# A convolutional attention block on Trainium2: the row of w comes by a VectorE block transpose, and att times w is put off by one image

## The chip, the core and the metric

The kernel runs on one core of one Trainium2 chip, on a batch of 16 images. The metric is the device time of one execution in microseconds (us). The engines are called TensorE (PE in the rows; PEld is its weight load), VectorE (DVE), ScalarE (ACT), GpSimd (POOL) and SyncE (SP, which issues the DMAs).

## The reference, cut to what matters

```python
# x: (16, 256, 32, 32); 32 groups of 8 channels; 8 heads of 32 channels
x = x + attention(_gn(x))
x = x + depthwise_7x7(_gn(x)) + bias

def attention(x):
    p = W_qkv @ x + b_qkv                       # q = k = v = p, per image 256 x 1024
    att = softmax(p_h @ p_h.T * 1024 ** -0.5)   # per head 32 x 32
    return W_proj @ (att @ p_h) + b_proj
```

Since q, k and v are one tensor, the kernel never makes p. With G the Gram matrix of the centred image, the scores of a head are `Wq G Wq^T` plus a rank-one part `N * w w^T`. Here w, one number for each of the 256 channels, is the mean of p over the image (`W_qkv @ mu + b_qkv`). The product `att @ w`, called `aw`, goes into the means of the attention's output, from which the second normalisation is made at the end.

## The kernel before, in words

There are two stages. The first takes the images one by one, in some 18 us each; the second is the depthwise convolution on TensorE with banded weights, and is not touched. Every engine runs its own program, written by hand in the order in which its instructions stand; semaphores join them. Channels lie on the 128 partitions in two halves (`CH = 2`, index h), so a column such as `wcol` is 128 x 2. The first stage is a software pipeline: step i does the Gram matrix and the softmax of image i, the output product of image i - 1 (`x1`, L957), and the statistics, the normalisation and the transposes of image i + 1.

One step, as far as the change and the prediction touch it:

- TensorE: `columns` (L922, the product of the weights with mu), `gram_half` (L940), `x1`, four transposes (L981), `diag` times a matrix of ones (L985), `x1`, `gram` times the weights (L992), half an `x1`, the scores into the bank `SN` (L1002), `x1`, the first transposes of the next image (L889), half an `x1`, `att` times the projection (L1016), more transposes (L889), and a product into `SN` (L1025), whose end is the semaphore `n_done`.
- VectorE: on `n_done` it copies `nT` out of `SN` (L821, L822). Then come w itself (`w0`, L725; `wcol`, L737), the statistics of the next image (`bn_stats` L654 and the chain `group_stats`, L615 to L625, with L616 a two-input operation on 32 elements), the gathering of the Gram matrix (L749, L760), the bias of the scores (L782), `image_norm` (L630 to L649), `sum_squares` (L685), and the softmax: scores plus bias (L792), maximum, and, after ScalarE's exponential, the division (L798). Two `split_lo` (L701) follow, then `aw` (L809), and two more `split_lo`.
- ScalarE: `diagonal` (L539, which makes `diag` out of `wcol`), copies out of PSUM (L547, L521, L552, L555, L569), the normalisation of the next image (L495), the exponential (L561, each with a read of its accumulator), `split_hi` (L501), and the copy of `aw` into its column of `aw_all` (L574).
- GpSimd: the squares of a finished image (L424), a fold of them in three additions (L415), and a power for the statistics (L409, four elements a partition).

Before the change, w becomes a row by way of TensorE: ScalarE writes `wcol` onto the diagonals of two 128 x 128 blocks, TensorE multiplies a matrix of ones with them (every row of the result is w), and ScalarE copies that to `w_bc`, times N. The bias is then `w_bc * wcol + mask`, where `mask` is 0 inside a head and -1e30 outside:

```python
T.matmul(CW[:, C:2 * C], ones[:, :], diag[:, :, :].rearrange("p h c -> p (h c)"), start=True, stop=True)   # L985
ins = V.scalar_tensor_tensor(diag[:, h, :], w_bc[:, h * P:(h + 1) * P], wcol[:, h:h + 1],                  # L782
                             mask[:, :], ALU.mult, ALU.add)
ins = V.tensor_tensor_reduce(diag[:, h, :], att[:, h, :], w_bc[:, h * P:(h + 1) * P], 1.0, 0.0,            # L809
                             ALU.mult, ALU.add, aw[:, h:h + 1])
```

Of the kernel before, what the change touches and what calls it, by code (L numbers as in the profile page):

```python
# [26 lines left out]
ALU = mybir.AluOpType  # L27
# [92 lines left out]
def build(nc, x, wqT, wq, wpT, bq, bp, cbias, book, ident_d, mask_d, spread_d, edge_d, out):  # L120
    ctx = ExitStack()
    with ctx:
# [15 lines left out]
        ident, mask, ones = sb("ident", [P, P]), sb("mask", [P, P]), sb("ones", [P, P])  # L138
# [34 lines left out]
        w_bc = soft_room[:, 1, :]  # L173
        shifts = soft_room[:, :, :].rearrange("p u (c b) -> p u c b", b=B)
        diag = sb("diag", [P, CH, P])
# [75 lines left out]
        zt_done, gram_out, w_ready, w_out = sem("zt_done"), sem("gram_out"), sem("w_ready"), sem("w_out")  # L251
        cols_done, diag_ready, wbc_done, wbc_out = sem("cols_done"), sem("diag_ready"), sem("wbc_done"), sem("wbc_out")
# [49 lines left out]
        def _(sp):  # L302
# [6 lines left out]
            for dst, src in ((ident[:, :], ident_d), (wqT_sb, wqT.rearrange("(h p) c -> p h c", p=P)),  # L309
                             (mask[:, :], mask_d), (bq_sb, bq), (bp_sb, bp), (cb_sb, cbias),  # L310
                             (edge[:, :], edge_d),
                             (wpT_sb, wpT.rearrange("(h p) c -> p h c", p=P)),
                             (wq_sb, wq.rearrange("(h p) c -> p h c", p=P))):
                sp.dma_start(dst, src).then_inc(consts_loaded, 16)
# [173 lines left out]
        def _(act):  # L488
# [22 lines left out]
            def step(i, cycle, turn):  # L511
# [3 lines left out]

                def copy_out(j):
# [18 lines left out]
                def diagonal():  # L535

                    act.wait_ge(w_ready, i + 1)
                    for h in range(CH):
                        ins = nc.scalar.activation(diag[:, h, :], ident[:, :], ACT.Copy, scale=wcol[:, h:h + 1])  # L539
                    ins.then_inc(diag_ready, 1)  # L540

                if stage_b:
                    diagonal()
# [4 lines left out]
                if not stage_b:  # L548
                    diagonal()
                copy_out(0)  # L550
                act.wait_ge(wbc_done, i + 1)
                nc.scalar.activation(w_bc, CW[:, C:2 * C], ACT.Copy, scale=float(N)).then_inc(w_out, 1)  # L552
# [3 lines left out]
                if more:  # L556
                    normalise(i + 1, nxt, 0)
                    normalise(i + 1, nxt, 1)
                act.wait_ge(nmax_ready, i + 1)
# [13 lines left out]
                act.wait_ge(aw_ready, i + 1)  # L573
                nc.scalar.activation(aw_all[:, :, i], aw, ACT.Copy).then_inc(aw_kept, 1)  # L574
# [22 lines left out]
        def _(dve):  # L597
# [121 lines left out]
            def step(i, cycle, turn):  # L719
# [10 lines left out]
                if not stage_a:  # L730
                    V.scalar_tensor_tensor(beta[:, :, :], CW[:, 0:CH * B].rearrange("p (h b) -> p h b", h=CH), 1.0 / N,
                                           mean_bp[:, :, :], ALU.mult, ALU.add).then_inc(beta_ready, 1)
                if stage_a:
# [3 lines left out]
                    V.tensor_tensor(wcol, w0, bq_sb, ALU.add).then_inc(w_ready, 1)  # L737
                if only(i, B):
# [5 lines left out]
                def half_gram(h):  # L744
# [6 lines left out]
                    ins.then_inc(z_out, 1)  # L751

# [24 lines left out]
                if stage_a:  # L777

                    dve.wait_ge(w_out, i + 1)
                    soft.start(i)  # L780
                    for h in range(CH):
                        ins = V.scalar_tensor_tensor(diag[:, h, :], w_bc[:, h * P:(h + 1) * P], wcol[:, h:h + 1],  # L782
                                                     mask[:, :], ALU.mult, ALU.add)
                    ins.then_inc(wbc_out, 1)
# [4 lines left out]
                if stage_a:  # L789
                    dve.wait_ge(s_done, i + 1)  # L790
                    dve.wait_ge(wbc_out, i + 1)
                    soft.link(V.tensor_tensor(att, SN[:, 0:C].rearrange("p (h e) -> p h e", h=CH), diag[:, :, :], ALU.add))  # L792
# [6 lines left out]
                    ins.then_inc(att_ready, 1)  # L799
                if more:  # L800
                    split_lo(i + 1, 0)
                    split_lo(i + 1, 1)
                if stage_a:

                    dve.wait_ge(att_ready, i + 1)
                    if stage_b:
                        dve.wait_ge(aw_kept, i)
                    for h in range(CH):
                        ins = V.tensor_tensor_reduce(diag[:, h, :], att[:, h, :], w_bc[:, h * P:(h + 1) * P], 1.0, 0.0,  # L809
                                                     ALU.mult, ALU.add, aw[:, h:h + 1])  # L810
                    ins.then_inc(aw_ready, 1)
                    soft.end()
# [60 lines left out]
        def _(pe):  # L873
# [32 lines left out]
            def step(i, cycle, turn):  # L906
# [4 lines left out]
                def columns():  # L911

                    if stage_b:
                        pe.wait_ge(wbc_out, i)
# [64 lines left out]
                for m in range(CH):  # L979
# [4 lines left out]
                pe.wait_ge(diag_ready, i + 1)  # L984
                T.matmul(CW[:, C:2 * C], ones[:, :], diag[:, :, :].rearrange("p h c -> p (h c)"), start=True, stop=True)\  # L985
                    .then_inc(wbc_done, 1)
# [125 lines left out]
```

## Time and profile before

| | |
|---|---|
| median of 3 runs | 515.36 us (515.09 to 515.41) |
| profiled execution, its own time | 515.29 us |
| its span | 513.5 us |
| busy: TensorE, VectorE, ScalarE, GpSimd | 491.5, 419.9, 325.3, 204.6 us |
| granted clock of TensorE | 0.998 |

The span runs from the first instruction to the last; 1.8 us of the execution lie outside it. A line number such as L792 is a line of the kernel before. "Idle before" is the time for which an engine stood still ahead of an instruction, and the name behind the arrow is whoever ended that. Rows of an engine in order of time may overlap: the start of an instruction can lie before the end of the one ahead of it.

### The profile page before, as it was taken

Reading aid. Unit: us, or ns where it says so; the run is one execution under the profiler, and the core shown is the slowest. Engines: PE = TensorE matmul, PEld = TensorE weight load, DVE = VectorE, ACT = ScalarE, POOL = GpSimd, SP = SyncE. Lnnn points to the kernel's source line nnn. Section 1 sums busy time; section 2 is a strip of 40 time slices with the busy share of each in tenths; the row PEclk is TensorE's granted clock in tenths of the full one; section 3 lists DMA queues with packets and bytes.
Section 4 is the critical chain, followed back from the end, with each engine's and each line's share of the span. In section 5 each row is a group of like instructions: output and inputs, shape, how many; then the busy total and the mean of one; then the engine's idle time right before and its main releaser. Section 6 shows DMA issues by size and latency. Waiting matters only on the chain.

```text
span 513.5 us, 10846 instructions
## 1 busy us (share of the span) xinstructions
PE 491.5 (96%) x3498; PEld 431.8 (84%) x3498; DVE 419.9 (82%) x1132; ACT 325.3 (63%) x842; POOL 204.6 (40%) x113
## 2 busy tenths in 40 slices
PE   2899899999999999999999999999999999999995
PEld 2578678778877878878887778999999999999994
DVE  4876977877887787788778538599999999999995
ACT  1456267456556646745654736688888888878860
POOL 3101552553464265256336427624161433335220
PEclk9999999999999999999999999999999999999999
DMA  7732022022022102202000001125344371734336
GB/s 252 166 106 78 5 84 81 2 83 82 8 76 82 45 36 82 82 0 82 0 2 1 0 17 22 55 70 158 112 113 128 97 205 46 198 101 124 114 114 153
DMA packets 52805, 41.89 MB, mean 82 GB/s; under 512 B 12146, under 2 KB 46526, under 8 KB 52766
## 3 DMA queue, kind: packets, MB, share of 16 engines
q1 hardware_dynamic: 52780, 41.57, 28.1%
q8 instruction: 14, 0.23, 0.2%
q14 instruction: 11, 0.09, 0.1%
HBM read 24.63 MB, written 17.05 MB: 81 GB/s over the span
## 4 chain that ended last, share of the span: by engine, by line
PE 87%; DVE 4%; ACT 2%; DMA 2%; POOL 1%; issue 1%; SPq 1%; DVEq 0%; POOLq 0%
PE bank L957 20%; PE bank L1062 11%; PE bank L1064 10%; PE bank L1063 9%; PE bank L940 9%; PE bank L1025 6%; PE bank L889 5%; PE bank L992 5%; PE bank L1002 3%; PE bank L1016 3%; PE bank L902 2%; PE bank L981 1%; PE bank L985 1%; DVE yT L863 1%; ACT band L508 1%
## 5 line engine op out<-in xcount | busy, mean ns | idle before, releaser
L508 ACT ACTIVATE band<-bank,edge 128x192 f32<-128x192 f32 x488 | 153.7, 530 | 30.6 <-PE bank L1064 25.2
L468 POOL TENSOR_TENSOR yT<-yT,soft_room 128x2048 f32 (+3 forms) x20 | 66.4, 3327 | 103.8 <-DMA soft_room<-shift_rows 103.1
L1062 PE MATMUL bank<-yT,band 128*128 (+1 forms) x512 | 104.0, 285 | 0.2 <-DVE nt_room L861 0.2
L1064 PE MATMUL bank<-yT,band 128*128 (+1 forms) x512 | 99.0, 275 | 0.0
L424 POOL TENSOR_TENSOR band<-yT 128x2048 f32 (+1 forms) x14 | 50.4, 3600 | 116.3 <-ACT yT L521 116.3
L1063 PE MATMUL bank<-yT,band 128*128 (+1 forms) x512 | 95.6, 268 | 0.0
L957 PE MATMUL bank<-nt_room,band 128*128 128x256 f32 x352 | 84.6, 380 | 0.5 <-ACT yT L521 0.5
L863 DVE TENSOR_TENSOR yT<-yT,weights 128x512 f32 x64 | 82.5, 1290 | 0.0
L1062 PEld LDWEIGHTS bank<-yT,band 128*128 128x128 f32 x512 | 77.4, 191 | 1.9 <-issue 0.5
L1063 PEld LDWEIGHTS bank<-yT,band 128*128 128x128 f32 x512 | 77.8, 192 | 0.0
L1064 PEld LDWEIGHTS bank<-yT,band 128*128 128x128 f32 x512 | 77.8, 192 | 0.0
L957 PEld LDWEIGHTS bank<-nt_room,band 128*128 128x128 f32 x352 | 64.9, 190 | 9.0 <-ACT yT L521 0.9
L521 ACT ACTIVATE yT<-bank 128x512 f32 (+1 forms) x64 | 39.2, 646 | 42.7 <-PE bank L957 42.6
L415 POOL TENSOR_TENSOR band<-band 128x1024 f32<-128x1024 f32 (+2 forms) x42 | 57.0, 1357 | 3.3
L865 DVE TENSOR_TENSOR yT<-yT,nt_room 128x512 f32 x64 | 55.6, 870 | 2.2
L701 DVE SCALAR_TENSOR_TENSOR band<-bank,band 128x512 f16<-128x512 f32 x64 | 41.1, 685 | 15.2 <-ACT band L501 14.0
L940 PE MATMUL bank<-band 128*128 128x512 f16 (+1 forms) x256 | 51.7, 352 | 0.1
L861 DVE TENSOR_TENSOR nt_room<-bank,weights 128x512 f32<-128x512 f32 x64 | 43.8, 684 | 6.3 <-PE bank L1064 3.9
L940 PEld LDWEIGHTS bank<-band 128*128 128x128 f16 x256 | 23.4, 97 | 22.2 <-DVE band L701 1.8
L957 PE MATMUL bank<-nt_room,yT 128*128 128x256 f32 x160 | 38.5, 379 | 0.0
L501 ACT ACTIVATE band<-bank 128x512 f16<-128x512 f32 x64 | 34.6, 597 | 3.1 <-PE bank L889 3.1
L539 ACT ACTIVATE diag<-ident,columns_room 128x128 f32<-128x128 f32 x32 | 11.1, 394 | 37.0 <-DVE columns_room L737 37.0
(117 smaller groups left out, 726.5 us busy)
## 6 DMA issues: line engine op xcount, KB each, us to landing
out<-yT SPq DMA_DIRECT2D x15, 1024.0 KB, 5.7
yT<-in_x SPq DMA_DIRECT2D x10, 1024.0 KB, 5.4
band<-in_x SPq DMA_DIRECT2D x5, 1024.0 KB, 5.4
weights<-table_rows SPq DMA_DIRECT2D x16, 256.0 KB, 3.4
soft_room<-shift_rows SPq DMA_DIRECT2D x16, 128.0 KB, 6.0
band<-in_x SPq DMA_DIRECT2D x2, 512.0 KB, 4.5
out<-yT SPq DMA_DIRECT2D x2, 512.0 KB, 3.8
taps<-book_wide SPq DMA_DIRECT2D x12, 24.5 KB
```

What stands on the lines that cost most here:

```text
L415: ins = pool.tensor_tensor(sq[:, :, 0:half_rows], sq[:, :, 0:half_rows], sq[:, :, half_rows:2 * half_rows], ALU.add)
L424: pool.tensor_tensor(sq, own, own, ALU.mult).then_inc(squared, 1)
L468: return pool.tensor_tensor(own, own, shifts[:, u, chans, images].rearrange("p c b -> p b c").unsqueeze(3) .to_broadcast([P, images.stop - ...
L508: ins = nc.scalar.activation(dst, src, ACT.Copy, scale=keep)
L861: V.tensor_tensor(scaled[q % 2], CONV[q][:, :].rearrange("p (c b h) -> p b c h", b=B, h=HG), scale, ALU.mult)\
L863: V.tensor_tensor(own, own, shift, ALU.add).then_inc(add_link, 1)
L865: V.tensor_tensor(own, own, scaled[q % 2], ALU.add).then_inc(sum_ready, 1)
L940: ins = T.matmul(GRAM[h][:, h * P:2 * C], xcT[:, k, 0, h * P:(h + 1) * P], xcT[:, k, :, :].rearrange("p t c -> p (t c)")[:, h * P:2 * C], ...
L957: ins = T.matmul(X1[b][:, g * C:(g + 1) * C], xc[last][:, k, (2 * j + g) * P:(2 * j + g + 1) * P], nT[:, k, :], start=(k == 0), stop=(k == ...
L1062: T.matmul(dst[:, c, :, :], band[:, par, CB + ch, :], src, start=True, stop=False)
L1063: T.matmul(dst[:, c, :, 1:HG], band[:, par, 2 * CB + ch, :], src[:, :, 0:HG - 1], start=False, stop=False)
L1064: ins = T.matmul(dst[:, c, :, 0:HG - 1], band[:, par, ch, :], src[:, :, 1:HG], start=False, stop=True)
```

## The change

- VectorE makes the row of w itself. Behind `wcol` it transposes, in blocks of 32 x 32, `wcol` spread over 32 columns, so that each row of a head's block holds that head's 32 numbers (`w_rows`, kept for three images).
- The bias is written by four operations, one for each set of 32 partitions, into the blocks of the heads alone: `w_rows * N * wcol`. All else of `bias` holds -1e30, which is loaded once, in place of `mask`, by a DMA of twice the size.
- `diagonal`, the matmul with ones and the copy `w_bc` go, with their semaphores.
- `aw` of image i - 1 is made in step i, behind `sum_squares` and ahead of that step's softmax, by four products on 32 partitions each and one sum (`weigh_rows`); ScalarE's copy of it stands ahead of the exponential. The last image's follows its own softmax.
- N is left out of `aw` and so of `beta`, where 1 / N goes.

```diff
+                    dve.wait_ge(w_ready, i + 1)
+                    V.transpose(w_rows[:, turn, :, :], wcol.unsqueeze(2).to_broadcast([P, CH, HEAD])).then_inc(rows_ready, 1)
...
+                def weigh_rows(image, at):
+
+                    if not only(image, 0):
+                        dve.wait_ge(aw_kept, image)
+                    for p0 in range(0, P, HEAD):
+                        own = slice(p0, p0 + HEAD)
+                        ins = V.tensor_tensor(w_att[own, :, :], att[own, :, own], w_rows[own, at, :, :], ALU.mult)
+                    ins.then_inc(w_att_ready, 1)
+                    dve.wait_ge(w_att_ready, image + 1)
+                    V.tensor_reduce(aw, w_att, AX.X, ALU.add).then_inc(aw_ready, 1)
...
-                    dve.wait_ge(w_out, i + 1)
-                    soft.start(i)
-                    for h in range(CH):
-                        ins = V.scalar_tensor_tensor(diag[:, h, :], w_bc[:, h * P:(h + 1) * P], wcol[:, h:h + 1],
-                                                     mask[:, :], ALU.mult, ALU.add)
-                    ins.then_inc(wbc_out, 1)
+                    dve.wait_ge(rows_ready, i + 1)
+                    for p0 in range(0, P, HEAD):
+                        own = slice(p0, p0 + HEAD)
+                        ins = V.scalar_tensor_tensor(bias[own, :, own], w_rows[own, turn, :, :], float(N),
+                                                     wcol[own, :].unsqueeze(2).to_broadcast([HEAD, CH, HEAD]), ALU.mult, ALU.mult)
+                    ins.then_inc(bias_ready, 1)
...
                 if stage_a:
+                    if stage_b:
+                        weigh_rows(i - 1, (turn + 2) % 3)
                     dve.wait_ge(s_done, i + 1)
-                    dve.wait_ge(wbc_out, i + 1)
-                    soft.link(V.tensor_tensor(att, SN[:, 0:C].rearrange("p (h e) -> p h e", h=CH), diag[:, :, :], ALU.add))
+                    dve.wait_ge(bias_ready, i + 1)
+                    soft.start(i)
+                    soft.link(V.tensor_tensor(att, SN[:, 0:C].rearrange("p (h e) -> p h e", h=CH), bias[:, :, :], ALU.add))
...
-                    for h in range(CH):
-                        ins = V.tensor_tensor_reduce(diag[:, h, :], att[:, h, :], w_bc[:, h * P:(h + 1) * P], 1.0, 0.0,
-                                                     ALU.mult, ALU.add, aw[:, h:h + 1])
-                    ins.then_inc(aw_ready, 1)
...
-                pe.wait_ge(diag_ready, i + 1)
-                T.matmul(CW[:, C:2 * C], ones[:, :], diag[:, :, :].rearrange("p h c -> p (h c)"), start=True, stop=True)\
-                    .then_inc(wbc_done, 1)
...
-                        ins = nc.scalar.activation(diag[:, h, :], ident[:, :], ACT.Copy, scale=wcol[:, h:h + 1])
...
-                nc.scalar.activation(w_bc, CW[:, C:2 * C], ACT.Copy, scale=float(N)).then_inc(w_out, 1)
...
                     normalise(i + 1, nxt, 1)
+                if stage_b:
+                    keep_aw(i - 1)
                 act.wait_ge(nmax_ready, i + 1)
...
-                             (mask[:, :], mask_d), (bq_sb, bq), (bp_sb, bp), (cb_sb, cbias),
+                             (bias[:, :, :], mask_d.unsqueeze(1).to_broadcast([P, CH, P])), (bq_sb, bq), (bp_sb, bp), (cb_sb, cbias),
...
-                        pe.wait_ge(wbc_out, i)
+                        pe.wait_ge(w_ready, i)
```

How the instructions move. On VectorE, from w to the statistics of the next image, there stood before:

```order
L725 TENSOR_REDUCE columns_room<-bank 128x2
L737 TENSOR_TENSOR columns_room<-columns_room 128x2
L755 ISA
L654 BN_STATS bn<-yT 128x6 x3
L746 ISA
L749 SCALAR_TENSOR_TENSOR band<-bank,band 128x128 x2
L654 BN_STATS bn<-yT 128x6
```

and now (`columns_room` holds the columns, `soft_room` holds `att`, `w_rows` and `w_att`):

```order
L722 TENSOR_REDUCE columns_room<-bank 128x2
L734 TENSOR_TENSOR columns_room<-columns_room 128x2
L736 STREAM_TRANSPOSE soft_room<-columns_room 128x64
L765 ISA
L651 BN_STATS bn<-yT 128x6 x3
L745 ISA
L748 SCALAR_TENSOR_TENSOR band<-bank,band 128x128 x2
```

The transpose stands between `wcol` and the first statistics. Further on, VectorE came to the softmax, and from it to `aw`, like this before:

```order
L685 TENSOR_REDUCE squares<-band 128x4x4
L792 TENSOR_TENSOR soft_room<-bank,diag 128x256
L114 ISA
L793 TENSOR_REDUCE columns_room<-soft_room 128x2
L114 REGISTER_ALU
L794 TENSOR_SCALAR columns_room<-columns_room 128x2
L796 RECIPROCAL columns_room<-columns_room 128x2
L114 REGISTER_ALU
L798 TENSOR_SCALAR soft_room<-soft_room,columns_room 128x128 x2
L701 SCALAR_TENSOR_TENSOR band<-bank,band 128x2x256 x2
L809 ISA diag,columns_room<-soft_room 128x128
L809 ISA columns_room 128x1
```

and now:

```order
L682 TENSOR_REDUCE squares<-band 128x4x4
L758 TENSOR_TENSOR soft_room<-soft_room 32x64 x4
L761 TENSOR_REDUCE columns_room<-soft_room 128x2
L805 TENSOR_TENSOR soft_room<-bank,bias 128x256
L114 ISA
L806 TENSOR_REDUCE columns_room<-soft_room 128x2
L114 REGISTER_ALU
L807 TENSOR_SCALAR columns_room<-columns_room 128x2
L809 RECIPROCAL columns_room<-columns_room 128x2
L114 REGISTER_ALU
L811 TENSOR_SCALAR soft_room<-soft_room,columns_room 128x128 x2
L698 SCALAR_TENSOR_TENSOR band<-bank,band 128x2x256 x4
```

Five instructions for `aw` of the image before now stand between `sum_squares` and the scores (L805 in the changed kernel); the pair L809 behind the first two `split_lo` is gone. On TensorE one row goes, between the four transposes L981 (L988 now) and `x1`; before:

```order
L957 MATMUL bank<-nt_room,band 128x256 x4
L981 MATMUL bank<-ident,band 128x128 x4
L985 MATMUL bank<-diag,ones 128x256
L957 MATMUL bank<-nt_room,band 128x256 x4
L992 MATMUL bank<-weights,band 128x256 x4
```

and now:

```order
L964 MATMUL bank<-nt_room,band 128x256 x4
L988 MATMUL bank<-ident,band 128x128 x4
L964 MATMUL bank<-nt_room,band 128x256 x4
L996 MATMUL bank<-weights,band 128x256 x4
L964 MATMUL bank<-nt_room,band 128x256 x2
```

The product of `x1` follows the transposes at once.

## Rows read from the trace of the kernel before

**Rows 1.** The page: busy time by engine, and the chain that ended last.

```profile
PE 491.5 (96%) x3498; PEld 431.8 (84%) x3498; DVE 419.9 (82%) x1132; ACT 325.3 (63%) x842; POOL 204.6 (40%) x113
PE 87%; DVE 4%; ACT 2%; DMA 2%; POOL 1%; issue 1%; SPq 1%; DVEq 0%; POOLq 0%
```

**Rows 2.** Windows, image 8: us; busy of PE, PEld, DVE, ACT, POOL (instructions); clock; DMA.

```profile
163.86:182.10 18.24, 18.24 (x116) 14.98 (x114) 14.36 (x57) 10.65 (x22) 8.68 (x6) 1.00 0.19 57
```

**Rows 3.** Timeline of DVE, image 8: start, us, engine, line, operation, tiles, count, idle before.

```profile
163.86 0.29 DVE L821 COPY nt_room<-bank 128x128 f32<-128x128 f32 x1 [0.28 <-PE bank L1025]
...
164.97 0.16 DVE L737 TENSOR_TENSOR columns_room<-columns_room 128x2 f32<-128x2 f32 x1
...
168.84 0.43 DVE L616 SCALAR_TENSOR_TENSOR dev<-columns_room,stat_t 128x32 f32<-128x32 f32 x1
169.30 0.19 DVE L617 TENSOR_TENSOR dev<-dev 128x32 f32<-128x32 f32 x1
169.53 0.19 DVE L623 TENSOR_TENSOR dev<-dev,stat_t 128x32 f32<-128x32 f32 x1
...
170.66 0.60 DVE L782 SCALAR_TENSOR_TENSOR diag<-soft_room,columns_room,mask 128x128 f32<-128x128 f32 x2
171.28 0.18 DVE L630 TENSOR_SCALAR back<-columns_room 128x32 f32<-128x32 f32 x1
...
173.55 0.68 DVE L685 TENSOR_REDUCE squares<-band 128x128 f32 x2
175.09 0.42 DVE L792 TENSOR_TENSOR soft_room<-bank,diag 128x256 f32<-128x256 f32 x1 [0.86 <-PE bank L1002]
```

**Rows 4.** Lines: out<-in, shapes, count; busy us, mean ns; idle before.

```profile
L621 DVE STREAM_TRANSPOSE stat_t<-stat 128x64 f32<-128x64 f32 x16 | 3.9, 246 | 0.5
L782 DVE SCALAR_TENSOR_TENSOR diag<-soft_room,columns_room,mask 128x128 f32<-128x128 f32 x32 | 9.7, 344 | 0.2 <-ACT soft_room L552 0.2
```

**Rows 5.** Waits over the whole span: total us, times, longest us.

```profile
DVE soft_room L792 <- PE bank L1002: 16.2, 15, 3.7
```

**Rows 6.** Timeline of DVE: the same instruction in images 1 and 2.

```profile
45.80 0.42 DVE L792 TENSOR_TENSOR soft_room<-bank,diag 128x256 f32<-128x256 f32 x1 [1.83 <-PE bank L1002]
...
65.67 0.43 DVE L792 TENSOR_TENSOR soft_room<-bank,diag 128x256 f32<-128x256 f32 x1 [0.75 <-PE bank L1002]
```

**Rows 7.** Timeline of ACT, the softmax of image 7.

```profile
155.50 2.36 ACT L495 ACTIVATE yT<-yT,columns_room 128x1024 f32<-128x1024 f32 x2
...
158.28 0.19 ACT L561 ACTIVATION_READ_ACCUMULATOR soft_room<-soft_room,columns_room 128x1 f32 x1
158.37 0.39 ACT L561 ACTIVATE soft_room<-soft_room,columns_room 128x128 f32<-128x128 f32 x1
158.66 0.19 ACT L561 ACTIVATION_READ_ACCUMULATOR soft_room<-soft_room,columns_room 128x1 f32 x1
159.01 1.08 ACT L501 ACTIVATE band<-bank 128x512 f16<-128x512 f32 x2 [0.17 <-PE bank L889]
```

**Rows 8.** Timeline of PE, image 8.

```profile
169.15 0.60 PE L985 MATMUL bank<-diag,ones 128*128 128x256 f32 x2
169.59 1.89 PE L957 MATMUL bank<-nt_room,band 128*128 128x256 f32 x8
```

**Rows 9.** Timeline of POOL, image 8.

```profile
165.01 4.22 POOL L415 TENSOR_TENSOR band<-band 128x1024 f32<-128x1024 f32 x3
170.22 1.02 POOL L409 TENSOR_TENSOR columns_room<-columns_room 128x4 f32<-128x4 f32 x1 [0.99 <-DVE columns_room L625]
```

**Rows 10.** Timeline of DVE, behind the softmax of image 7.

```profile
162.30 1.29 DVE L701 SCALAR_TENSOR_TENSOR band<-bank,band 128x512 f16<-128x512 f32 x2 [0.95 <-ACT band L501]
```

**Rows 11.** DMA issues: out<-in, count, KB each, us to landing.

```profile
weights<-in_wq SPq DMA_DIRECT2D x1, 256.0 KB, 3.6
...
mask<-in_mask SPq DMA_DIRECT2D x1, 64.0 KB, 3.4
```

**Rows 12.** Timeline of POOL, then of DVE, at the start of image 2's step.

```profile
53.85 3.48 POOL L415 TENSOR_TENSOR band<-band 128x1024 f32<-128x1024 f32 x2
...
53.92 2.31 DVE L737 TENSOR_TENSOR columns_room<-columns_room 128x2 f32<-128x2 f32 x1
```

More of the change, by code:

```diff
@@ L137, in build @@
         taps = sb("taps", [PARTS * TAPS, SLOTS, C], BF16)
-        ident, mask, ones = sb("ident", [P, P]), sb("mask", [P, P]), sb("ones", [P, P])
+        ident, ones = sb("ident", [P, P]), sb("ones", [P, P])
         squares = sb("squares", [P, 4, C // CH // 32, CH, B])
@@ L172, in build @@
         att = halves(soft_room[:, 0, :])
-        w_bc = soft_room[:, 1, :]
+        w_rows = soft_room[:, 1, 0:3 * CH * HEAD].rearrange("p (t h e) -> p t h e", t=3, h=CH)
+        w_att = soft_room[:, 1, 3 * CH * HEAD:4 * CH * HEAD].rearrange("p (h e) -> p h e", h=CH)
         shifts = soft_room[:, :, :].rearrange("p u (c b) -> p u c b", b=B)
-        diag = sb("diag", [P, CH, P])
+        bias = sb("bias", [P, CH, P])
         bn = sb("bn", [P, CH, 2, 6])
@@ L250, in build @@
         gram_done, hl_out, z_out = sem("gram_done"), sem("hl_out"), sem("z_out")
-        zt_done, gram_out, w_ready, w_out = sem("zt_done"), sem("gram_out"), sem("w_ready"), sem("w_out")
-        cols_done, diag_ready, wbc_done, wbc_out = sem("cols_done"), sem("diag_ready"), sem("wbc_done"), sem("wbc_out")
+        zt_done, gram_out = sem("zt_done"), sem("gram_out")
+        w_ready, rows_ready, bias_ready = sem("w_ready"), sem("rows_ready"), sem("bias_ready")
+        w_att_ready = sem("w_att_ready")
+        cols_done = sem("cols_done")
         u_done, u_out, s_done = sem("u_done"), sem("u_out"), sem("s_done")
@@ L514, in step, with keep_aw @@
                 nxt = (turn + 1) % 3
+                def keep_aw(image):
+                    act.wait_ge(aw_ready, image + 1)
+                    nc.scalar.activation(aw_all[:, :, image], aw, ACT.Copy).then_inc(aw_kept, 1)
                 def copy_out(j):
@@ L533, in step @@
                     return
-                def diagonal():
-                    act.wait_ge(w_ready, i + 1)
-                    for h in range(CH):
-                        ins = nc.scalar.activation(diag[:, h, :], ident[:, :], ACT.Copy, scale=wcol[:, h:h + 1])
-                    ins.then_inc(diag_ready, 1)
-                if stage_b:
-                    diagonal()
                 for h in range(CH):
@@ L547, in step @@
                     nc.scalar.activation(z_sb[:, h, :], GRAM[h][:, C:2 * C], ACT.Copy, scale=SPLIT ** -2).then_inc(hl_out, 1)
-                if not stage_b:
-                    diagonal()
                 copy_out(0)
-                act.wait_ge(wbc_done, i + 1)
-                nc.scalar.activation(w_bc, CW[:, C:2 * C], ACT.Copy, scale=float(N)).then_inc(w_out, 1)
                 copy_out(1)
@@ L572, in step @@
                     split_hi(i + 1, 3)
-                act.wait_ge(aw_ready, i + 1)
-                nc.scalar.activation(aw_all[:, :, i], aw, ACT.Copy).then_inc(aw_kept, 1)
+                if only(i, B - 1):
+                    keep_aw(i)
                 if only(i, 3):
@@ L730, in step @@
                 if not stage_a:
-                    V.scalar_tensor_tensor(beta[:, :, :], CW[:, 0:CH * B].rearrange("p (h b) -> p h b", h=CH), 1.0 / N,
-                                           mean_bp[:, :, :], ALU.mult, ALU.add).then_inc(beta_ready, 1)
+                    V.tensor_tensor(beta[:, :, :], CW[:, 0:CH * B].rearrange("p (h b) -> p h b", h=CH), mean_bp[:, :, :],
+                                    ALU.add).then_inc(beta_ready, 1)
                 if stage_a:
@@ L799, in step @@
                     ins.then_inc(att_ready, 1)
+                    soft.end()
                 if more:
@@ L802, in step @@
                     split_lo(i + 1, 1)
-                if stage_a:
+                if only(i, B - 1):
                     dve.wait_ge(att_ready, i + 1)
-                    if stage_b:
-                        dve.wait_ge(aw_kept, i)
-                    for h in range(CH):
-                        ins = V.tensor_tensor_reduce(diag[:, h, :], att[:, h, :], w_bc[:, h * P:(h + 1) * P], 1.0, 0.0,
-                                                     ALU.mult, ALU.add, aw[:, h:h + 1])
-                    ins.then_inc(aw_ready, 1)
-                    soft.end()
+                    weigh_rows(i, turn)
                 if more:
```

## The prediction

> **What bounds the kernel now.** The page first: TensorE is busy for 96% of the span and makes 87% of the chain that ended last [rows 1]. In the windows one step of the first stage, cut where VectorE is handed the product of L1025, lasts 18.24 us, and TensorE is busy in all of it at the full clock, VectorE in 14.36 [rows 2]. So what TensorE is spared is time won, until another loop becomes as long as 18.24 us. There is one that is nearly so: product of L1025, VectorE's chain up to the softmax, ScalarE's exponential and copies, and L1025 again.
>
> Its slack is read from VectorE's and ScalarE's timelines. VectorE starts at 163.86 and works with hardly a gap until L685 ends, at 173.55 + 0.68 = 174.23; then it stands for 0.86 us, until TensorE's scores are there and L792 can start [rows 3]. Over the span that wait is 16.2 us in 15 times, 3.7 of it once, in image 15 [rows 5]; images 1 and 2 have 1.83 and 0.75 [rows 6]. That leaves 9.9 us for the twelve images 3 to 14, or **0.83 each**. An instruction that waits for nothing starts 0.08 before the end of the one ahead (two L782 of 0.344 take 0.60 [rows 3, 4]), so the room is 0.91. A second piece of slack lies on ScalarE. The second exponential starts 0.09 after the first read of the accumulator; L501 could therefore start at 158.66 + 0.09 = 158.75, but starts at 159.01, waiting for TensorE's transposes [rows 7]: 0.26. From there ScalarE works without a gap up to the copy that L1025 waits for. **The loop's slack is 0.91 + 0.26 = 1.17 us an image.**
>
> **The change part by part, for images 3 to 14.**
>
> *TensorE* loses L985: the next product starts 0.44 after it [rows 8]. If TensorE stayed the bound, 16 images would give 7.0 us.
>
> *The transpose* has the shape of L621, 246 ns [rows 4]. It waits for the instruction ahead, which costs 0.03 as from L617 to L623 [rows 3], and the next instruction starts between 0.08 before its end and 0.03 after it: the statistics start 0.28 to 0.38 later than behind the 0.16 of L737 less 0.08. I take 0.28. Most of this is hidden in a wait that is there already. L616 lasts 0.43, while L617, as large, takes 0.19 [rows 3]; L616 ends 0.04 behind the third L415 of GpSimd, at 165.01 + 4.22 = 169.23 [rows 9], which it waited for. Started at 169.12 it ends at 169.31 instead of 169.27, so 0.05 is left (0.13 with 0.38). If GpSimd were not there, the whole 0.28 would count.
>
> *The bias.* Two L782 go, four operations of 64 elements on 32 partitions come. By L617 with 32 elements (0.19) and L792 with 256 (0.42), one of 64 takes 0.23 [rows 3]. What the trace has no row for is how far such operations overlap, since every VectorE instruction of this stage works on partitions 0 to 127. Bounds: 0.14 from start to start (0.23 less the 0.08) and 0.26 (0.23 and the 0.03 of a semaphore). I take 0.23, no overlap: the nearest rows in size, L617 and L623, are spaced 0.23. The four end at 170.66 + 0.05 + 4 x 0.23 = 171.63, and L630 starts there instead of at 171.28 (today it starts 0.04 behind the power L409, 170.22 + 1.02): **+0.35** with the transpose's 0.05.
>
> The Trainium skill (VectorE: DVE Perf Modes, section Two Vector instructions with no wait between them) says that an instruction whose operands start in another set of 32 partitions than those ahead of it starts only when all earlier ones have finished. No run here shows that; by this rule the spacing would be the duration and the sum the one below, and by the overlap that the two L782 show it would be that of rival 1.
>
> *aw in front of the softmax.* Four products, 4 x 0.23, then 0.03, then a sum of 64 elements, also 0.23, whose successor L805 starts 0.08 before its end: **+1.10**. It replaces the two L809 behind `split_lo`; there VectorE waits 0.95 for ScalarE anyway [rows 10], so their going gives nothing. Queued behind the five are L805, the exponential and, through it, everything on ScalarE up to L1025.
>
> *ScalarE* is spared L539 and L552, which stood in waits: 0. Its copy of `aw` now precedes the exponential. The normalisation ends at 155.50 + 2.36 = 157.86 [rows 7]; the sum is done as L805 starts, over 1 us before the maximum that the exponential waits for, so the copy is hidden: 0. Without that cover its 0.2 would count in full. TensorE's `columns` wait for w instead of the bias, which is earlier: 0; dropping 1 / N from one instruction: 0.
>
> Together: 0.35 + 1.10 = 1.45 of new work against 1.17 of slack, so the loop becomes 0.28 longer than the 18.24 of today, and the 0.44 that TensorE is spared turns into waiting. **12 x 0.28 = +3.4.**
>
> **The other images.** Image 0: TensorE waits for VectorE there, 0. Image 1 has 1.83 + 0.08 + 0.26 = 2.17 of slack against 0.28 + 0.30 + 1.10 = 1.68 (no L415 beside it, so nothing of the transpose is hidden): TensorE's bound, less a later L760: -0.3. Image 2 has 0.75 + 0.08 + 0.26 = 1.09 against 1.68: +0.6. Image 15, with no statistics to make, keeps TensorE's gain: -0.44. The load of the mask doubles to 128 KB ahead of the first work; 192 KB more take 0.2 longer from issue to landing [rows 11], so 64 KB some 0.1 to 0.3: +0.2. These give +0.1, and the sum is +3.5. Against the profiled execution's own 515.29, which stands 0.07 under the median of the runs, the time is **518.8 us**.
>
> With the high ends (spacing 0.26, transpose 0.38) an image costs 0.52 + 1.19 - 1.17 = 0.54, and the total is 522. With 0.20 for the spacing it is about 515.5.
>
> **Rivals.**
>
> 1. *The eight small operations overlap as full ones do.* At 0.14 apart the bias hides behind L409 (+0.05) and `aw` costs 4 x 0.14 + 0.08 + 0.03 + 0.15 = 0.82. That is 0.87 against 1.17: the loop becomes 0.30 shorter, TensorE's gain is mostly kept, and 12 x 0.30 + 0.3 + 0.44 - 0.2 = 4.1 give **511.2**, faster. It decides at a spacing of about 0.19. For it: nothing but the partitions sets these operations apart from the overlapping L782. Against it: no row overlaps two different sets of partitions. Chance 0.17; 0.07 more for an in-between spacing, within a microsecond of today.
> 2. *The bias waits for the power.* L616, with two inputs in SBUF, waited for L415. If the bias did the same with L409, it would begin near 171.29 and end 0.4 later than taken: 12 x 0.4, **523.6**. Against it: L782 has two such inputs, starts 0.44 after L409 does, and takes its usual 344 ns (mean of 32) [rows 3, 4, 9]. The Trainium skill (SBUF — State Buffer, section Who interferes with whom) says that a VectorE instruction with two SBUF inputs contends with a GpSimd one that reads SBUF, and the one that starts first blocks the other; L616 agrees, L782 beside L409 does not. Chance 0.05.
> 3. *w meets the fold in every image.* L737 starts at 164.97, 0.04 before L415 [rows 3, 9]. In image 2 it started 0.07 after it, and took 2.31 instead of 0.16 [rows 12]. If the changed order brought L415 ahead by that 0.04, each image would pay 2.15, lose the 0.23 hidden in L616, and the 0.28: about **547**. Against it: both start a fixed time behind ScalarE's copies, which run without a gap in both kernels. Chance 0.03.
>
> **How the numbers follow.** The forecast has 0.68. A measurement tells about 0.2%, 1.03 us, from no change, so "same" is 514.3 to 516.4: the in-between case and the lowest end of the forecast's range, 0.07. Faster is rival 1 and a little of the in-between, 0.19; slower is the rest, 0.74. The range takes the forecast (515.5 to 522), the in-between case and rival 2, together 0.80: 514.0 to 524.0. Rivals 1 and 3 lie outside.
>
> **What would show it.** Right: L758 and L792 of the changed kernel spaced by about their own 0.23; no idle time left in front of L805; none in front of the first L504 (the old L501); TensorE idle for some 0.7 in each image ahead of L1020 (the old L1016), waiting for `att`; a step of about 18.5 us; L734 (the old L737) at 0.16. Wrong: spacings of 0.14 with a step near 17.9, the four of the bias stretched beside the power, or an L734 of over 2 us.

## The result and the profile after

The changed kernel takes **518.17 us** (median; 517.68 to 519.31), the kernel before 515.38 beside it: ratio 1.0053, interval 1.0041 to 1.0065. Its profiled execution takes 518.36, with a span of 516.6, 3.1 more than before. Line numbers of the changed kernel are its own: L736 is the transpose, L792 the bias, L758 and L761 are `aw`, L805 the scores, L504 the old L501, L529 the old L521, L566 the old L569, L1020 the old L1016, L1029 the old L1025.

The page, busy time and chain, against [rows 1]:

```profile
PE 491.0 (95%) x3466; PEld 424.7 (82%) x3466; DVE 431.4 (84%) x1196; ACT 307.3 (59%) x794; POOL 206.5 (40%) x113
PE 58%; DVE 27%; issue 6%; ACT 3%; DMA 2%; POOL 1%; SPq 1%; DVEq 0%; ACTq 0%; POOLq 0%
```

TensorE has less to do, but its share of the chain went from 87% to 58%, and VectorE's from 4% to 27%: the bound has passed to the loop through VectorE. The window of image 8, against [rows 2]:

```profile
165.18:183.54 18.36, 18.20 (x114) 14.43 (x111) 15.07 (x61) 9.49 (x19) 8.69 (x6) 1.00 0.19 57
```

The step takes 18.36 for 18.24, and TensorE, which was busy in all of it, is now idle for 0.16. VectorE's timeline of the same image, against [rows 3]:

```profile
166.49 0.24 DVE L736 STREAM_TRANSPOSE soft_room<-columns_room 128x64 f32<-128x64 f32 x1
166.66 1.84 DVE L651 BATCH_NORM_STATS2 bn<-band 128x6 f32<-128x512 f32 x3
...
170.41 0.29 DVE L613 SCALAR_TENSOR_TENSOR dev<-columns_room,stat_t 128x32 f32<-128x32 f32 x1
...
172.08 0.89 DVE L792 SCALAR_TENSOR_TENSOR bias<-soft_room,columns_room 32x64 f32<-32x64 f32 x4
173.00 0.18 DVE L627 TENSOR_SCALAR back<-columns_room 128x32 f32<-128x32 f32 x1
...
175.87 0.90 DVE L758 TENSOR_TENSOR soft_room<-soft_room 32x64 f32<-32x64 f32 x4
176.79 0.22 DVE L761 TENSOR_REDUCE columns_room<-soft_room 128x2 f32<-128x64 f32 x1
176.93 0.41 DVE L805 TENSOR_TENSOR soft_room<-bank,bias 128x256 f32<-128x256 f32 x1
```

Four small operations take 0.89 or 0.90, one behind the other. L613 still waits for GpSimd's fold, but ends 0.29 after its start and not 0.43, which hides most of the transpose; 0.11 of it is left, counted from the copy of `nT`, and not the predicted 0.05, as the fold too ends 0.11 later. L805 follows L761 with no idle time; it starts 176.93 - 165.18 = 11.75 behind the first copy of `nT`, where L792 started at 175.09 - 163.86 = 11.23: **0.52 later** (the prediction's 1.45 - 0.91 gives 0.54).

The waits of the whole span (total, times, longest):

```profile
PEld bank L1020 <- DVE soft_room L811: 8.6, 15, 0.7
...
ACT aw_all L522 <- DVE columns_room L761: 2.9, 2, 2.7
...
DVE soft_room L805 <- PE bank L1006: 2.0, 1, 2.0
...
ACT band L504 <- PE bank L896: 1.6, 1, 1.6
```

TensorE's weight loads wait for `att` ahead of L1020, 0.57 on average (8.6 by 15), where the prediction had some 0.7; its matmul rows show 0.17 of that in image 8. The 16.2 us ahead of the scores [rows 5] are down to 2.0, the one wait of image 15. The second line is new and was not forecast: once, ScalarE waits 2.7 us for `aw`.

For the bookkeeping a step is cut at the starts of the first copy of `nT` (L821, now L828), and image 15 is taken with the tail up to the first convolution matmul:

| profiled executions, us | before | after | difference | forecast |
|---|---|---|---|---|
| up to the product of image 0 | 34.58 | 35.21 | +0.64 | +0.2 |
| image 1 | 18.23 | 17.83 | -0.40 | -0.3 |
| image 2 | 19.88 | 20.25 | +0.38 | +0.6 |
| images 3 to 14 | 218.83 | 220.32 | +1.49 | +3.4 |
| image 15 and tail | 28.83 | 29.69 | +0.86 | -0.44 |
| convolution | 193.14 | 193.24 | +0.10 | 0 |

The sum, 3.07, is near the forecast's 3.5, but it is put together otherwise: images 3 to 14 cost less than half of their term, and image 15 with the tail came out 1.3 above its own.

### Where the 0.28 became 0.12

ScalarE's timeline in image 8, behind the softmax, after:

```profile
178.04 0.40 ACT L558 ACTIVATE soft_room<-soft_room,columns_room 128x128 f32<-128x128 f32 x1 [0.70 <-DVE columns_room L807]
...
178.82 1.06 ACT L504 ACTIVATE band<-bank 128x512 f16<-128x512 f32 x2
179.78 1.15 ACT L529 ACTIVATE yT<-bank 128x512 f32 x2
180.86 0.60 ACT L566 ACTIVATE band<-bank 128x512 f32<-128x512 f32 x1
```

and before, ScalarE and then TensorE:

```profile
176.20 0.40 ACT L561 ACTIVATE soft_room<-soft_room,columns_room 128x128 f32<-128x128 f32 x1
...
177.25 1.08 ACT L501 ACTIVATE band<-bank 128x512 f16<-128x512 f32 x2 [0.17 <-PE bank L889]
178.22 1.17 ACT L521 ACTIVATE yT<-bank 128x512 f32 x2
179.42 0.60 ACT L569 ACTIVATE band<-bank 128x512 f32<-128x512 f32 x1
```

```profile
178.35 1.03 PE L1016 MATMUL bank<-weights,soft_room 128*128 128x256 f32 x4
```

Counted from the copy of `nT` (165.18 and 163.86), the exponential is 0.52 later; L504, which no longer waits, 13.64 for 13.39, is 0.25 later, so the 0.26 of slack was there; L566, 15.68 for 15.56, is 0.12 later, and so is the next step. Another 0.12 went at L566. Before, L569 started 0.03 *behind* the end of L521 (178.22 + 1.17 = 179.39), though an operation that waits for nothing starts some 0.07 ahead of it, as L566 does now (179.78 + 1.15 = 180.93). It waited for TensorE's L1016, which ended at 179.38. That is a third place of slack, 0.03 + 0.07 = 0.1 wide, with no idle time of 0.1 to show it. The loop's slack was 1.27, and 1.45 of work against it leaves 0.18; measured were 0.12 in image 8 and 0.125 on average (1.49 by 12), the rest being one or two hundredths in each of the three places.

Image 8 is close to the mean, but the steps of images 3 to 14 run from 18.21 to 18.47, where before all took 18.23 or 18.24. L805 comes 11.60 to 11.86 behind the copy of `nT` (11.74 in the mean, 0.52 later than before). The gain at the first L504 is 0.26 to 0.28 in all twelve, and that at L566 is there in all but image 5, where L566 again starts 1.19 behind L529 and not 1.08. The scatter arises for the most part in VectorE's small operations between L627 and L758; its cause stays open.

### The tail

The last image has no next one, and its `aw` stands behind its own softmax. VectorE, GpSimd, ScalarE and TensorE there, in the changed kernel:

```profile
307.15 4.24 DVE L758 TENSOR_TENSOR soft_room<-soft_room 32x64 f32<-32x64 f32 x4
...
307.71 3.60 POOL L457 TENSOR_TENSOR band<-yT 128x2048 f32<-128x2048 f32 x1 [8.61 <-ACT yT L529]
...
311.43 0.22 DVE L761 TENSOR_REDUCE columns_room<-soft_room 128x2 f32<-128x64 f32 x1
...
311.68 0.21 ACT L522 ACTIVATE aw_all<-columns_room 128x2 f32<-128x2 f32 x1 [2.74 <-DVE columns_room L761]
...
312.03 1.04 PE L936 MATMUL bank<-aw_all,weights 128*128 128x16 f32 x8 [1.04 <-ACT aw_all L522]
```

Four products that take 0.90 elsewhere take 4.24. The square L457 begins 0.56 after the first of them, when three have begun; the fourth alone takes 3.55 (elsewhere 0.216) and ends at 311.39, just behind the square (311.31). This is L737 of image 2 [rows 12] over again, and L734 there takes 2.30 in the changed kernel too. The Trainium skill (SBUF — State Buffer, section Who interferes with whom) has the rule, two SBUF inputs on VectorE against a GpSimd operation that reads SBUF; here the trace agrees, while the four L792 beside the power (0.89 in all) again do not show it.

### The profile page after: what moved, and what is told of

The parts are those of the page before. It is cut to its first block, busy times and chain, and to the rows that moved or that the text cites. A ratio compares the mean times of both kernels' runs of the same rounds, so it can differ in the third digit from the quotient of the medians.

```text
span 516.6 us, 10784 instructions
## 1 busy us (share of the span) xinstructions
PE 491.0 (95%) x3466; PEld 424.7 (82%) x3466; DVE 431.4 (84%) x1196; ACT 307.3 (59%) x794; POOL 206.5 (40%) x113
## 4 chain that ended last, share of the span: by engine, by line
PE 58%; DVE 27%; issue 6%; ACT 3%; DMA 2%; POOL 1%; SPq 1%; DVEq 0%; ACTq 0%; POOLq 0%
PE bank L1066 11%; PE bank L1068 10%; PE bank L1067 9%; PE bank L964 6%; PE bank L1029 5%; DVE bn L651 4%; PE bank L896 3%; PE bank L1020 3%; PE bank L947 2%; DVE soft_room L758 2%; PE bank L909 2%; PE bank L996 2%; DVE bias L792 2%; ACT soft_room L558 2%; DVE band L748 1%
## 5 line engine op out<-in xcount | busy, mean ns | idle before, releaser
L471 POOL TENSOR_TENSOR yT<-yT,soft_room 128x2048 f32 (+3 forms) x20 | 68.4, 3429 | 100.1 <-DMA soft_room<-shift_rows 99.3
L870 DVE TENSOR_TENSOR yT<-yT,weights 128x512 f32 x64 | 75.2, 1175 | 0.0
L529 ACT ACTIVATE yT<-bank 128x512 f32 (+1 forms) x64 | 39.0, 640 | 47.4 <-PE bank L964 47.3
L872 DVE TENSOR_TENSOR yT<-yT,nt_room 128x512 f32 x64 | 59.3, 927 | 2.2
L546 ACT ACTIVATE band<-bank 128x256 f32<-128x256 f32 x32 | 12.3, 383 | 63.7 <-PE bank L947 63.7
L504 ACT ACTIVATE band<-bank 128x512 f16<-128x512 f32 x64 | 34.2, 590 | 1.7 <-PE bank L896 1.6
```

The source lines that it names most:

```text
L471: return pool.tensor_tensor(own, own, shifts[:, u, chans, images].rearrange("p c b -> p b c").unsqueeze(3) .to_broadcast([P, images.stop - ...
L870: V.tensor_tensor(own, own, shift, ALU.add).then_inc(add_link, 1)
L872: V.tensor_tensor(own, own, scaled[q % 2], ALU.add).then_inc(sum_ready, 1)
```

## The experiments

Step and tail are cut as above, out of each profiled execution; ratios are to the kernel before, with 95% intervals.

| kernel | median, us | ratio | image 2 | mean of 3 to 14 | 15 and tail |
|---|---|---|---|---|---|
| before | 515.4 | 1 | 19.88 | 18.24 | 28.83 |
| changed | 518.17 | 1.0053 (1.0041 to 1.0065) | 20.25 | 18.36 | 29.69 |
| no_products | 510.97 | 0.9912 (0.9897 to 0.9927) | 19.98 | 17.83 | 28.42 |
| same_rows | 510.09 | 0.9894 (0.9879 to 0.9909) | 19.97 | 17.84 | 28.40 |
| twice | 534.55 | 1.0359 (1.0343 to 1.0375) | 19.12 | 19.29 | 35.36 |
| pool_waits | 516.09 | 1.0008 (0.9999 to 1.0017) | 18.31 | 18.37 | 29.56 |
| aw_own | 557.92 | 1.0835 (1.0808 to 1.0862) | 20.38 | 21.24 | 28.44 |
| full_bias | 514.54 | 0.9986 (0.9976 to 0.9995) | 19.97 | 18.10 | 29.69 |
| aw_in_gap_fold | 514.65 | 0.9988 (0.9978 to 0.9998) | 18.03 | 17.83 | 35.40 |
| full_both | 509.77 | 0.9902 (0.9889 to 0.9916) | 19.97 | 17.85 | 28.46 |
| full_both_fold | 508.47 | 0.9864 (0.9849 to 0.9879) | 18.02 | 17.85 | 28.46 |
| before_no_ones | 509.71 | 0.9895 (0.9880 to 0.9910) | 19.72 | 17.82 | 28.41 |
| before_fold | 514.10 | 0.9969 (0.9958 to 0.9980) | 18.24 | 18.24 | 28.84 |

The kernel before, measured again beside each of them, took 515.2 to 515.8. The profiled execution of `full_both_fold` took 512.21, 3.7 over its median, and 3.4 of that lie in its convolution (196.6 for 193.2 in `full_both`), so its steps can be read. Line numbers shift by a few from kernel to kernel; the tiles tell which operation a row is.

**no_products**

```diff
-                    for p0 in range(0, P, HEAD):
-                        own = slice(p0, p0 + HEAD)
-                        ins = V.tensor_tensor(w_att[own, :, :], att[own, :, own], w_rows[own, at, :, :], ALU.mult)
...
-                    V.tensor_reduce(aw, w_att, AX.X, ALU.add).then_inc(aw_ready, 1)
+                    V.tensor_reduce(aw, w_rows[:, at, :, :], AX.X, ALU.add).then_inc(aw_ready, 1)
```

> The changed kernel without the four products of att with w (left out; the sum that follows reads w's rows instead, so aw is not what the reference needs). Theory (the loop product - VectorE - softmax - ScalarE - product is the bound of images 3 to 14): the step there loses 4 x 0.22 = 0.90 of loop, falls under TensorE's own 17.80 and stops there, 18.36 - 17.80 = 0.56 less an image, 6.7 in all; image 2 some 0.8 less; the last image's products no longer stand behind GpSimd's square, 1.3 less: 509.4 us, and TensorE waits no more ahead of L1020. Rival (the products lie beside other work, and the time went elsewhere, to TensorE's clock or its new order): steps stay at 18.36, only the tail's 1.3 goes: 516.9.

The steps stop at 17.83 (17.80 expected), and the tail loses 1.27. The time is 1.6 over the expected one. Image 2 lost only 0.3 and not 0.8, as its fold holds it and not the products, which is 0.5 of that; the steps make 0.4, and the convolution of this execution took 0.7 longer (194.0).

**same_rows**

```diff
-                        ins = V.tensor_tensor(w_att[own, :, :], att[own, :, own], w_rows[own, at, :, :], ALU.mult)
+                        ins = V.tensor_tensor(spare[low, p0 // HEAD, :, :], att[low, :, own], w_rows[low, at, :, :], ALU.mult)
```

(`low` is partitions 0 to 31; the bias likewise.)

> The changed kernel with all eight small operations on partitions 0 to 31, each with a destination of its own (the bias and aw are then wrong for the other heads; sizes and counts are those of the changed kernel). Theory (an operation on another set of 32 partitions waits for the end of the one ahead): starts now lie 0.14 to 0.15 apart, each four is 0.25 to 0.3 shorter, the loop falls to TensorE's 17.80, 12 x 0.56 = 6.7 and image 2's 0.5 go: 511.0 us. Rival (operations of 64 elements are spaced by their own duration on any partitions): spacing 0.22, 518.2 us.

VectorE's timeline of this kernel, image 8:

```profile
168.13 0.61 DVE L793 SCALAR_TENSOR_TENSOR bias<-soft_room,columns_room 32x64 f32<-32x64 f32 x4
...
171.60 0.61 DVE L759 TENSOR_TENSOR spare<-soft_room 32x64 f32<-32x64 f32 x4
```

The same four take 0.61 for 0.90: start to start 0.135 (median) in place of 0.227, and 0.206 long in place of 0.217. The four of the bias differ from those of the changed kernel in their partitions alone. **It is the set of partitions, and nothing else, that makes the eight wait for one another**, and the sign of the change hangs on it: this is rival 1's world, and its 511.2 comes out as 510.1, with steps of 17.84. The Trainium skill's rule that the prediction weighed (VectorE: DVE Perf Modes, section Two Vector instructions with no wait between them) has an operation that starts in another set of 32 partitions wait until all earlier ones have finished. The traces of both kernels agree: on four sets the spacing is no shorter than the duration, on one set it is. The tail gains as well: four at 0.135 have all begun before the square.

**twice**

```diff
+                    for p0 in range(0, P, HEAD):
+                        own = slice(p0, p0 + HEAD)
+                        ins = V.tensor_tensor(spare[own, :, :], att[own, :, own], w_rows[own, at, :, :], ALU.mult)
```

> The changed kernel with the four products of aw made a second time, into a place that nothing reads. Theory (VectorE ahead of the softmax has no slack left): 4 x 0.22 = 0.90 more in each of images 2 to 14, 11.7, in image 1 some 0.4 (0.5 of slack is left there), none in image 15 (TensorE is late there), 0.9 in the tail: 531 us. Rival (part of it still lies in slack, or the bound is elsewhere): below 525 us.

The mean step grows by 0.93 for 0.90 of work, so in images 3 to 14 nothing of the products is hidden. The time is 3.5 over the expected one. The tail, where the second four are held as well (3.10), takes 5.7 more in place of 0.9; against that, image 2 is 1.1 shorter in place of 0.9 longer, as its L735 starts at 55.03, 0.04 ahead of the fold (55.07), and takes 0.16.

**pool_waits**

```diff
+            pool.wait_ge(aw_ready, B)
             own = yT[:, B - 2, :, :]
...
+                if first:
+                    pool.wait_ge(w_ready, 3)
                 fold(i, (squared, i + 1))
```

> The changed kernel with two waits more on GpSimd: the square of image 14 waits until the last aw is made, and the first fold of image 0's squares (in image 2's step) until w is made. Theory: the last products take 0.9 and not 4.2, the first convolution starts 1.0 to 1.3 sooner (GpSimd's own squares start 0.7 later); L734 of image 2 takes 0.16 and not over 2, and that step falls from 20.25 to about 18.4: 518.2 - 1.2 - 1.9 = 515.1 us. Rival (the tail is bound by GpSimd's squares, which now come later; image 2 is long for another reason): 518.2 us or up to 0.7 more.

Half of it holds: image 2 goes to 18.31. The tail gains 0.13 and not 1.2, and the time is 1.0 over the expected one. VectorE and GpSimd there:

```profile
304.53 0.90 DVE L761 TENSOR_TENSOR soft_room<-soft_room 32x64 f32<-32x64 f32 x4
...
310.00 1.95 DVE L616 SCALAR_TENSOR_TENSOR dev<-columns_room,stat_t 128x32 f32<-128x32 f32 x1
```

```profile
305.85 3.60 POOL L460 TENSOR_TENSOR band<-yT 128x2048 f32<-128x2048 f32 x1 [9.40 <-DVE columns_room L764]
309.53 2.37 POOL L462 TENSOR_TENSOR band<-band 128x1024 f32<-128x1024 f32 x1
```

The products are back at 0.90, but GpSimd's fold, moved back, now holds L616, the next VectorE operation with two inputs in SBUF, for 1.95 (0.19 in the changed kernel's tail). The block was handed on, not removed.

**aw_own**

```diff
-                        weigh_rows(i - 1, (turn + 2) % 3)
...
-                if only(i, B - 1):
+                if stage_a:
                     dve.wait_ge(att_ready, i + 1)
                     weigh_rows(i, turn)
```

(ScalarE's copy of `aw` goes back with it, behind its last `split_hi`.)

> The changed kernel with aw made for its own image again, behind the first two L698, where the kernel before had it; the bias stays as changed. If place alone mattered, VectorE's idle time there (1.14) would hide the 1.1 of work, the loop would fall under TensorE's 17.83, and the time would be that of the kernel without products, 511 us. Theory (a product with two inputs in SBUF stands still once GpSimd's square L427 has begun): the four run from 15.6 to 16.5 behind the nT copy, the square begins at 15.9, so the last two or three wait for its end at 19.5, and the next L698 and L828 behind them come some 2.5 later: steps of 20.5, about 545 us.

The steps take 21.23, and the time is 13 over the expected 545. VectorE and GpSimd in one step:

```profile
199.87 4.21 DVE L755 TENSOR_TENSOR soft_room<-soft_room 32x64 f32<-32x64 f32 x4
204.10 0.22 DVE L758 TENSOR_REDUCE columns_room<-soft_room 128x2 f32<-128x64 f32 x1
...
206.53 1.02 DVE L731 TENSOR_TENSOR columns_room<-columns_room 128x2 f32<-128x2 f32 x1
```

```profile
200.34 3.64 POOL L427 TENSOR_TENSOR band<-yT 128x2048 f32 x1 [7.91 <-ACT yT L529]
```

The four are held in every image as in the tail, and L731, which makes `wcol`, meets the fold besides (1.02 for 0.16), which was not expected and is about what the steps have over the expected 20.5. Image 1 is longer still (22.66): there the four are held by the fold too, and take 6.48. Four products have no room where the old pair stood, so long as the square begins there.

**full_bias**, **full_both**, **full_both_fold**: w's row is spread over the four blocks by a stride of 0, which needs no operation on a single set of partitions; `full_both` does it for `aw` too, where `att` is 0 outside the heads' blocks.

```diff
+                    for h in range(CH):
+                        ins = V.scalar_tensor_tensor(halves4(bias, h), w_wide(turn, h), wcol[:, h:h + 1], mask4, ALU.mult, ALU.add)
...
+                        ins = V.tensor_tensor_reduce(halves4(gram[:, :, 0:P], h), halves4(att, h), w_wide(at, h), 1.0, 0.0,
+                                                     ALU.mult, ALU.add, aw[:, h:h + 1])
```

> The changed kernel with the bias made by two operations on all 128 partitions (the rows of w spread over the four blocks by a stride of 0, the mask added as in the kernel before; w is scaled by 32 so that N needs no operation); aw as changed. Theory: two overlapping operations take 0.60 and four that do not 0.90, the loop is 0.30 shorter in images 2 to 14, steps of 18.06, and 518.2 - 13 x 0.30 = 514.3 us. Rival (the bias lies beside the power L412 and costs nothing): 518.2 us.

> The changed kernel with bias and aw on all 128 partitions in two operations each, without the wait of the fold. Theory: images 1 and 3 to 15 run at TensorE's 17.83, image 2 keeps its fold (19.9 to 20.0), the tail keeps its 1.3: 508.5 + 1.9 = 510.4 us, 4.8 below the kernel before. Rival (the wait of the fold did more than image 2's step): above 511 us.

> The bias by two full operations, and aw, still put off ahead of the softmax, by two multiply-and-sum operations on all 128 partitions (att is 0 outside the heads' blocks); the fold of image 0 waits for w. Theory: the bias costs 0.60 for 0.90, aw 0.5 to 0.6 for 1.07, the loop is 0.8 shorter than 18.36 and falls under TensorE's 17.83; the last image's two start before GpSimd's square does, so the tail keeps its 1.3: 511.0 - 2.1 = 508.9 us. Rival (the operations that sum wait for each other, or aw is still too long): steps up to 18.1, 512 us; or the last pair still meets the square: 510.2 us.

`full_bias` takes 0.26 from the mean step (0.30 expected). VectorE in `full_both`, and its window of image 8:

```profile
168.22 0.60 DVE L801 SCALAR_TENSOR_TENSOR bias<-soft_room,columns_room,mask 128x128 f32<-128x128 f32 x2
...
171.71 0.28 DVE L768 CUSTOM_DVE_ANT_1 band<-soft_room 128x128 f32<-128x128 f32 x1
...
171.92 0.29 DVE L768 CUSTOM_DVE_ANT_1 band<-soft_room 128x128 f32<-128x128 f32 x1
...
172.29 0.42 DVE L813 TENSOR_TENSOR soft_room<-bank,bias 128x256 f32<-128x256 f32 x1
```

```profile
161.41:179.25 17.84, 17.84 (x115) 14.52 (x112) 14.35 (x58) 9.58 (x19) 8.70 (x6) 1.00 0.19 59
```

`aw` costs 172.29 - 171.71 = 0.58 for 1.06, TensorE has no idle time left, and the two products of the tail begin before the square, so that the tail, too, takes 28.46 for 29.69. `full_both_fold`, with the wait of the fold besides, takes 508.47 us and **beats both kernels**; before_fold, below, is the fair one to hold it against.

**aw_in_gap_fold**

```diff
-                        weigh_rows(i - 1, (turn + 2) % 3)
...
                     V.tensor_scalar(nmax, smax, -SCALE, None, ALU.mult).then_inc(nmax_ready, 1)
+                    if stage_b:
+                        weigh_rows(i - 1, (turn + 2) % 3)
```

> The changed kernel with the scores in a tile of their own, so that att lives on: the four products of aw stand in VectorE's wait for the exponential, their sum behind the first two L698, with ScalarE's copy behind it; and the fold of image 0 waits for w. Theory: the products are the same eight of 0.22, but 4 x 0.22 = 0.90 fits in the 0.95 of that wait; the loop falls under TensorE's 17.83 in every image, image 2 too, and only the last image's products still meet the square (1.3): 511 - 2.1 + 1.3 = 510.2 us. Rival (the products delay the reciprocal behind them, or ScalarE's exponential): 0.1 to 0.5 an image more, 512 to 517.

The eight narrow operations are the same, and with the products in VectorE's wait for the exponential the steps are TensorE's 17.83. The time is 4.4 over the expected one, and the cause is the tail (35.40 for 29.69). VectorE and GpSimd there:

```profile
300.86 5.14 DVE L761 TENSOR_TENSOR soft_room<-soft_room 32x64 f32<-32x64 f32 x4 [1.89 <-ACT aw_all L525]
```

```profile
299.43 3.60 POOL L460 TENSOR_TENSOR band<-yT 128x2048 f32<-128x2048 f32 x1 [8.71 <-ACT yT L532]
303.11 2.35 POOL L462 TENSOR_TENSOR band<-band 128x1024 f32<-128x1024 f32 x1
```

The last products wait for ScalarE's copy of the `aw` before, begin 1.43 after the square, and are held by the fold as well.

**before_no_ones** and **before_fold**

```diff
-                T.matmul(CW[:, C:2 * C], ones[:, :], diag[:, :, :].rearrange("p h c -> p (h c)"), start=True, stop=True)\
-                    .then_inc(wbc_done, 1)
...
+                if first:
+                    pool.wait_ge(w_ready, 3)
```

(the first two lines in one kernel, the last two in the other)

> The kernel before without the matmul with ones (left out; ScalarE copies a weight row into w_bc in its place, so the bias and aw are not what the reference needs); all else of the old path stands. Theory (TensorE bounds the kernel before, so what it is spared is won whole): steps of 17.83 in place of 18.24 in all images but 0 and 2: 515.2 - 14 x 0.41 = 509.5 us. Rival (another loop stands right behind TensorE even in the kernel before): part of it, 511 to 514 us.

> The kernel before with GpSimd's fold of image 0 waiting for w, and nothing else. Theory (L737 with two inputs in SBUF stands still behind a fold that started 0.07 ahead of it): the step of image 2 falls from 19.88 to TensorE's 18.24, and the time to 515.2 - 1.6 = 513.6 us. Rival (that step is long for another reason): 515.2 us.

The steps came as expected, 17.83 and, for image 2, 18.24; the times are 0.2 and 0.5 over. TensorE did bound the kernel before, by a step of 18.24, and 0.41 of the 0.44 that L985 stood for is won. Image 2's 1.64 was the fold alone; so of the 6.9 us of `full_both_fold`, 1.3 are a gain that the kernel before could have had too, and 5.6 (514.10 to 508.47) come from making w's row on VectorE. That is what leaving the matmul with ones out altogether gave as well (515.35 to 509.71): nothing of TensorE's gain is lost.

## Why the prediction was right or wrong

- **TensorE as the bound, and what it is spared**: right (before_no_ones).
- **The spacing of the eight, 0.23**: right (0.227), and with it the step on which the sign hung; same_rows shows that overlap would have given the forecast of rival 1. The pair of rows chosen as nearest, L617 and L623, gave the right number for another reason: L623 waits for L617. That was luck. (The lower bound, 0.23 less 0.08, is 0.15 and not 0.14.)
- **The transpose hidden in L616's wait, no idle time ahead of L805 or L504**: right, but for 0.11 of the transpose left in place of 0.05.
- **"From there ScalarE works without a gap up to the copy that L1025 waits for"**: wrong. The copy itself waited 0.1 for L1016. The term of images 3 to 14, +0.28 each, was mis-sized, for the most part by it: +0.125, 1.5 in all for 3.4. Image 2's came out at 0.38 for 0.6.
- **Image 15, "keeps TensorE's gain: -0.44"**: the failed step. The gain is there (28.41 for 28.83 in before_no_ones), but the products of the last `aw` meet GpSimd's square, which costs 29.69 - 28.42 = 1.27. The prediction had the block in rival 3, for `wcol`, and did not ask it of the five instructions that the change puts anew beside a square.
- **The load of the mask, +0.2**: it cannot be told from the scatter at the start. Up to the first Gram matmul the profiled executions scatter from 16.1 to 17.3, with means of 16.7 over the six kernels with the small mask and 16.75 over the seven with the large one. The +0.64 of the table lies within this scatter. Most of it is the warm-up, which began earlier and took longer (after, then before):

```profile
9.85 5.06 PE L886 MATMUL bank<-ones 128*128 128x128 f32 x22 [9.85 <-DMA weights<-in_wq]
```

```profile
10.19 4.18 PE L879 MATMUL bank<-ones 128*128 128x128 f32 x22 [10.19 <-DMA weights<-in_wq]
```

- **Rivals**: 1 false, and its price about right (same_rows: 0.40 an image where it had 0.30); 2 false, as the four L792 keep their 0.22 beside the power (its price was too low besides: four that begin at 171.29 would end 0.58 later than taken, not 0.4); 3 false where it was put (L734 stays at 0.16 in all but image 2), but its mechanism came true in the tail.

The sign came out for the reason given. That the time came out so close is luck: a term that was 1.9 too high stood against a missed 1.3 in the tail and 0.4 of scatter at the start.

## What to carry to other kernels

Cutting an operation into pieces on single sets of 32 partitions loses VectorE's overlap: four pieces of 64 elements took 0.90 where two full operations, with four times the area between them, took 0.60. Here a stride of 0 that fills the full width was the cheaper form, with the mask added for the bias and with the zeros of `att` in place of a mask for `aw`. Before an operation with two inputs in SBUF is put in a new place, look at what GpSimd begins there within its length, and at which operation inherits the block when GpSimd is moved. Slack is counted at every join of the loop: an operation that starts a little behind the end of the one ahead of it, where its like starts before that end, is waiting too.

## What the runs showed of the hardware beyond that

- A wait does not always show as idle time: L569's was 0.1 and shows as a start 0.03 behind an end.
- Four operations on one set of partitions are also shorter, 0.206 for 0.217, not only closer.
- The same warm-up of 22 matmuls took 4.18 in one execution and 5.06 in another, and the first Gram matmul came anywhere between 16.1 and 17.3. One profiled execution does not tell a term under 1 us at the start.
- Why the power lets VectorE's two-input operations through, while the square and the folds hold them, stays open; no run was made for it.
